# A four-input attention and LoRA kernel: the next input's norm one head pair earlier, its tiles transposed one per head pair

## The edit

- The norm of the next input (`std`) stands in pass 1, behind the statistics, and `scale_x` at the head of pass 2.
- Tiles go one per pass: tile 0 in pass 2 behind `attend`, tiles 1 to 6 in passes 3 to 8 ahead of the probabilities' transposes, with copy, filter and `x_hi` there too, and tile 7 in pass 8 behind `attend`. `x_hi` and `x_lo` of tiles 0 and 7 stand at the head of the pass after.
- Of the values' half 1, block 0 and block 1 stand in pass 0 (block 1 behind the queries and keys), blocks 2 and 3 in pass 1.
- Query/key chunks are split 2 chunks ahead instead of 3 (`QK_LEAD`).

```diff
--- before.py
+++ after.py
@@ -42,7 +42,7 @@
 SUMS = 3
 
 LOW_ON_DVE_FIRST = {1, 2, 5, 8, 11, 12, 15, 19, 20, 21, 23, 25, 29, 35, 36, 37, 40, 42, 46, 47}
-LEAD, SLOW_LEAD, KEEP_LEAD = 5, 3, 2
+LEAD, SLOW_LEAD, QK_LEAD, KEEP_LEAD = 5, 3, 2, 2
 LAG = 3
 
 SIDE = [
@@ -64,7 +64,8 @@
 ]
 
 FILL = {HP: 2, HP + 1: 3, HP + 2: 3}
-TURNS = {3: (0, 1), 4: (2, 3), 5: (4, 5), 6: (6,), 7: (7,)}
+TURN_FIRST = {3: 1, 4: 2, 5: 3, 6: 4, 7: 5, 8: 6}
+TURN_LAST = {2: 0, 8: 7}
 
 
 def slot_order(b, turn):
@@ -237,7 +238,7 @@
     def ahead(self, k):
 
         upto = k
-        while upto + 1 < len(CHUNKS) and upto < k + (LEAD if CHUNKS[upto + 1][0] == "conv" else SLOW_LEAD):
+        while upto + 1 < len(CHUNKS) and upto < k + {"conv": LEAD, "qk": QK_LEAD}.get(CHUNKS[upto + 1][0], SLOW_LEAD):
             upto += 1
         return upto
...
@@ -402,52 +403,59 @@
                     put("store", b - 1, 2, 2)
             self.settle()
             for i in range(HP + LAG):
+                head, first, last = 1 <= i <= HP, None, None
+                if more:
+                    first, last, late = TURN_FIRST.get(i), TURN_LAST.get(i), TURN_LAST.get(i - 1)
                 if i >= LAG:
                     self.project_wo(b, i - LAG)
-                turns, before = TURNS.get(i, ()) if more else (), TURNS.get(i - 1, ()) if more else ()
-                for kt in before[:1]:
-                    put("x_hi", b + 1, kt)
+                if more and i == 2:
+                    for t in range(TB):
+                        put("scale_x", b + 1, t)
+                if more and late is not None:
+                    put("x_hi", b + 1, late)
+                    put("x_lo", b + 1, late)
+                if first is not None:
+                    self.turn_x(b + 1, first)
+                    put("copy_x", b + 1, first)
+                    put("filter_x", b + 1, first)
+                    put("x_hi", b + 1, first)
                 if 2 <= i < HP + 2:
                     self.turn_prob(b, i - 2)
-                if 1 <= i <= HP:
+                if head:
                     self.scores(b, i - 1)
                     put("exp", b, i - 1, 0, 0)
                 if 2 <= i < HP + 2:
                     self.attend(b, i - 2)
-                for kt in turns:
-                    self.turn_x(b + 1, kt)
-                if 1 <= i <= HP:
+                if last is not None:
+                    self.turn_x(b + 1, last)
+                if head:
                     put("exp", b, i - 1, 0, 1)
                     put("normalise", b, i - 1, 0)
-                for kt in before[:1]:
-                    put("x_lo", b + 1, kt)
-                for kt in before[1:]:
-                    put("filter_x", b + 1, kt)
-                if 1 <= i <= HP:
+                if first is not None:
+                    put("x_lo", b + 1, first)
+                if head:
                     put("exp", b, i - 1, 1, 0)
                     put("exp", b, i - 1, 1, 1)
-                for kt in turns:
-                    put("copy_x", b + 1, kt)
-                if 1 <= i <= HP:
                     put("normalise", b, i - 1, 1)
+                if last is not None:
+                    put("copy_x", b + 1, last)
                 if i < 2 and more:
                     for t in (2 * i, 2 * i + 1):
                         put("x_stats", b + 1, t)
-                if i == 2 and more:
+                if i == 1 and more:
                     self.std("ln1", b + 1, 0, TB)
-                    for t in range(TB):
-                        put("scale_x", b + 1, t)
-                for kt in before[1:]:
-                    put("x_hi", b + 1, kt)
-                for t in ([0], range(1, TB), [])[min(i, 2)]:
-                    self.project_v(b, 1, t)
+                if i == 0:
+                    self.project_v(b, 1, 0)
+                elif i == 1:
+                    self.project_v(b, 1, 2)
+                    self.project_v(b, 1, 3)
                 if i < HP:
                     self.project_qk(b, i, 0)
                     self.project_qk(b, i, 1)
-                for kt in before[1:]:
-                    put("x_lo", b + 1, kt)
-                for kt in turns[:1]:
-                    put("filter_x", b + 1, kt)
+                if i == 0:
+                    self.project_v(b, 1, 1)
+                if last is not None:
+                    put("filter_x", b + 1, last)
                 if i == 0 and b and more:
                     for t in (TB - 2, TB - 1):
                         put("load_x", b + 1, t)
```

## What the kernel has to compute

```python
x = x + _layernorm(attn(_layernorm(x)))
x = x + _layernorm(lora_moe(_layernorm(x)))

# attn: conv of 3 taps, 1024 -> 768 columns, cut into q, k, v of 256 columns each
# 16 heads of 64 columns, causal softmax inside blocks of 128 rows
qh = einsum('btd,dhe->bthe', q, wq) + bq        # kh, vh alike
p = softmax(where(causal, scores, -1e9))
o = einsum('bhqk,bkhe->bqhe', p, vh)
out = (einsum('bqhe,hed->bqd', o, wo) + bo) @ proj_w + proj_b
```

## Where the time went without the edit

| | |
|---|---|
| three runs | 898.05, 899.24, 900.9 us (median 899.24) |
| profiled execution | 902.95 us, its span 900.8 us |
| TensorE products (PE) | 771.0 us busy, 86% of the span |
| VectorE (DVE) | 597.1 us, 66% |
| ScalarE (ACT) | 390.2 us, 43% |
| POOL | 343.1 us, 38% |
| mean granted TensorE clock | 0.93 of 2.4 GHz |

### One profiled run, no edit

How to read it: one execution, slowest core, us unless ns; L and a number is a source line. 1 busy time by engine, 2 the same in 40 slices (tenths; PEclk the granted TensorE clock), 3 DMA queues, 4 the chain that set the end, 5 groups by cost and what they waited for, 6 DMA issues and landing times.

```text
span 900.8 us, 14541 instructions
## 1 busy us (share of the span) xinstructions
PE 771.0 (86%) x5136; PEld 681.6 (76%) x5136; DVE 597.1 (66%) x1656; ACT 390.2 (43%) x958; POOL 343.1 (38%) x316
## 2 busy tenths in 40 slices
PE   2589878888999998888999998888999998997492
PEld 1489857676988987667989987767989987785381
DVE  5999834678487276688486375678486373564947
ACT  3444345566424325566424335566424325553132
POOL 2566653466555420245445320255445320211000
PEclk9879989898999999898999999898999899999756
DMA  7258963224695587111595586211585474223002
GB/s 223 87 205 270 353 238 129 95 99 151 207 361 204 188 289 272 60 58 36 183 318 198 196 302 241 71 48 36 205 305 203 158 267 162 80 97 117 0 1 93
DMA packets 104056, 153.29 MB, mean 170 GB/s; under 512 B 7344, under 2 KB 75952, under 8 KB 103984
## 3 DMA queue, kind: packets, MB, share of 16 engines
q1 hardware_dynamic: 93744, 120.90, 39.9%
q10 hardware_dynamic: 10240, 31.46, 9.2%
HBM read 120.88 MB, written 31.46 MB: 169 GB/s over the span
## 4 chain that ended last, share of the span: by engine, by line
PE 39%; DVE 27%; ACT 10%; issue 6%; POOL 4%; DMA 3%; ACTq 0%; DVEq 0%; POOLq 0%; SPq 0%
PE bank L760 8%; PE bank L761 7%; PE bank L762 7%; PE bank L856 4%; PE bank L894 4%; ACT prob L1010 4%; PE bank L837 3%; DVE work L1263 2%; DVE v L1254 2%; DVE stats L1256 2%; DVE prob_t L1235 2%; DVE prob L1219 2%; PE bank L887 2%; DMA w_pair<-kept_pairs 1%; ACT v L929 1%
## 5 line engine op out<-in xcount | busy, mean ns | idle before, releaser
L760 PE MATMUL bank<-f_hi,w_pair 128*128 128x256 f32 x768 | 223.0, 290 | 15.2 <-DVE f_lo L1142 7.1
L761 PE MATMUL bank<-f_lo,w_pair 128*128 128x256 f32 x768 | 218.8, 285 | 0.0
L762 PE MATMUL bank<-f_hi,w_pair 128*128 128x256 f32 x768 | 218.2, 284 | 0.0
L1382 POOL TENSOR_TENSOR w_pair<-raw,w_pair 128x512 fp32r<-128x512 f32 (+1 forms) x111 | 154.2, 1398 | 139.6 <-ACT w_pair L960 139.4
L760 PEld LDWEIGHTS bank<-f_hi,w_pair 128*128 128x128 f32 x768 | 149.0, 194 | 19.9 <-DVE f_lo L1142 8.6
L1393 POOL TENSOR_TENSOR prob<-prob,rtotal 128x512 f32<-128x512 f32 x64 | 79.6, 1248 | 214.9 <-DVE rtotal L1227 214.9
L761 PEld LDWEIGHTS bank<-f_lo,w_pair 128*128 128x128 f32 x768 | 149.1, 194 | 0.5
L762 PEld LDWEIGHTS bank<-f_hi,w_pair 128*128 128x128 f32 x768 | 148.4, 193 | 0.0
L1010 ACT ACTIVATE prob<-prob,ntop 128x128 f32<-128x128 f32 x256 | 99.3, 391 | 77.4 <-DVE ntop L1223 77.3
L960 ACT ACTIVATE w_pair<-raw 128x512 fp32r<-128x512 f32 (+1 forms) x120 | 71.5, 610 | 67.9 <-PE bank L762 44.2
L837 PE MATMUL bank<-k_t,q_t 64*128 64x128 f32 x512 | 60.4, 304 | 21.7 <-ACT q_t L1005 17.9
(11 more groups left out here) (128 smaller groups left out, 1511.3 us busy)
## 6 DMA issues: line engine op xcount, KB each, us to landing
w_pair<-kept_pairs SPq DMA_DIRECT2D x120, 512.0 KB, 4.6
raw<-conv_w SPq DMA_DIRECT2D x96, 256.0 KB, 4.2
kept_pairs<-w_pair ACTq DMA_DIRECT2D x40, 512.0 KB, 4.0
work<-x SPq DMA_DIRECT2D x32, 512.0 KB, 6.5
out<-work ACTq DMA_DIRECT2D x16, 512.0 KB, 4.3
w_pair<-kept_pairs SPq DMA_DIRECT2D x24, 256.0 KB, 3.1
v<-conv_w SPq DMA_DIRECT2D x12, 256.0 KB, 4.4
kept_pairs<-w_pair ACTq DMA_DIRECT2D x8, 256.0 KB, 2.8
```

What stands on the lines that cost most here:

```text
L760: pe.matmul(dst, w_h, m_h, start=start, stop=False)
L761: pe.matmul(dst, w_h, m_l, start=False, stop=False)
L762: return pe.matmul(dst, w_l, m_h, start=False, stop=stop)
L1382: pool.tensor_tensor(lo, raw_of(k)[:, 0:n], hi.bitcast(F32), ALU.subtract).then_inc(*split_low_pool.now(k))
```

## On the chip

New time over old: 0.9908, so faster.

| | before | with the change |
|---|---|---|
| median | 898.68 us (4 runs) | 890.49 us (4 runs) |
| a second comparison | 898.48 us (17 runs) | 888.69 us (6 runs) |
| ratio, 95% interval | | 0.9908 [0.9879, 0.9937]; 0.9904 [0.9884, 0.9923] |
| profiled execution | 902.95, span 900.8 | 893.23, span 891.3; the second 888.45, span 886.3 |

The change makes the kernel faster by 0.9 to 1.0%, 8 to 10 us (by the wider interval 0.6 to 1.2%), where 3.9 were forecast.

A forecast was written before the change was run, and what follows sets the result against it. Input 1's head stage is held by hand-overs, with no engine full. Input 0 -1.9, inputs 1 and 2 0.2 each, input 3 -2.4, together -3.9 on the median 899.24: 895.3, range 886 to 903.

The forecast's parts named there:

- second rival: TensorE's wait ahead of the last products is short enough or partly filled: three clock drops fewer, 888.1; chance 0.14.
- Input 0's start: Value copies go ahead of the later weight split; S0, the first head's scores, starts at 135.5 instead of 141.10: -5.6.
- Values and norm: Inputs 1 and 2: S1, the second head's scores, later behind the norm's chain, +1.5; input 3, without norm, -2.4.
- S1 to S3: Second to fourth head's scores: 0 in inputs 1 and 2 (ends -2 and +2.4); input 0 +2.3 for POOL's splits.
- S3 to S7: Fourth to eighth head's scores, one tile a head: 9.81 us, -7.6 in inputs 1 and 2; 10.80, -5.9 in input 0.
- first rival: VectorE's half of the filter stretches to 2.09 in every head: 905.3, slower by 0.7%; chance 0.15.
- The last tile: Inputs 0 to 2: tile 7's filter and split delay the last products with v, +3.9, clock drop +2.4: +6.3 each.
- S0's 0.5: The second block of values moves ahead of S0, the first head's scores, which is later by 0.5.
- fourth rival: The later split gives nothing: ScalarE waits at the next split instead, with q_t behind it: 900.9; chance 0.12.
- The third: Rival: the clock drops once more an input, between S1 and S3: 2 x 2.4, 900.1; chance 0.12.

The follow-up runs named there:

- run 3: The changed kernel with block 1 of the values back in the second pass, behind the exponentials: 888.97 us, ratio 0.9886.
- run 1: The changed kernel with query/key chunks split 3 chunks ahead again: 895.37 us, ratio 0.9957.
- run 5: The changed kernel with 4 transposes of the last head's probabilities issued five times in inputs 0 to 2, inside the last wait: 884.96 us, ratio 0.9848.
- run 2: The kernel before with query/key chunks split 2 ahead, nothing else: 895.21 us, ratio 0.9967.
- run 8: The changed kernel with the second pass's statistics moved into VectorE's pause behind the first head's masks: 885.48 us; with the last f_lo behind the probabilities' copy too, 873.4.
- run 9: The changed kernel with last f_lo behind the probabilities' copy, statistics early, and values' block 1 back in the second pass for inputs 0 to 2: 873.83 us, 0.9721.

## Review

### Why the prediction was right in direction and short in size

895.3 was forecast, with a range of 886 to 903; 890.5 and 888.7 came. That is near the 888.1 of the second rival (the clock stays up), but not by its way: the clock fell behind the last tile in all three inputs, in both profiles. By the forecast's own steps, from the profiles (before; the change's two; what the forecast's difference gives):

| us | before | change, two profiles | forecast |
|---|---|---|---|
| input 0: S0 after the first query/key load's issue | 19.40 | 16.55, 14.11 | 13.8 |
| input 0, S0 to S7 | 84.86 | 80.66, 80.71 | 82.3 |
| input 1, S0 to S7 | 82.43 | 76.33, 75.74 | 75.8 |
| input 2, S0 to S7 | 82.60 | 75.72, 76.22 | 76.0 |
| input 3, S0 to S7 | 63.51 | 60.42, 60.45 | 60.6 |
| S7 to the next S0, input 0 | 120.05 | 125.15, 125.02 | 126.9 |
| the same, input 1 | 118.56 | 123.96, 123.63 | 125.4 |
| the same, input 2 | 121.16 | 123.90, 124.08 | 128.0 |

- **Input 0's start, -5.6.** Right: -5.3 in the second profile. The sum starts the queries' and keys' products at the end of POOL's split, so their wait for it, 1.74 to 2.69 us, is in the number, though the text doesn't name it. What the sum leaves out is the clock drop that follows in the worse case, in which only 2.9 are gained.
- **Values and norm.** S1 is 11.82 after S0, behind the keys, against 12.4 forecast: the norm's chain takes 2.7 us (352.62 to 355.33), not 3.35. Input 3 gains 3.1 against 2.9. The forecast had the wait with its drop ahead of S1 and put it down to the norm alone. That moving block 1 empties TensorE there was not in the working; run 3 shows that it takes back about what input 3 gains.
- **S1 to S3.** 0 was forecast and 0.6 and -0.2 came in inputs 1 and 2 of the first profile; in input 0 +3.1 against +2.3.
- **S3 to S7.** 9.81 a head was forecast for inputs 1 and 2; 9.93 came. The filter's halves take 0.43 and 0.83 there, and from its start to the copy it is 1.10 as taken, so the first rival fell. In **input 0** the forecast took 2.09 for the filter and 10.80 a head, 43.2 in all; 41.3 and 41.6 came, three heads of about 10.1 and one of 11.06 in the first profile. This step was 1.6 to 1.9 us too dear. The row behind 2.09 is one in which the filter's second half began 1.2 us before the end of a split on POOL. With the lead undone, as in run 1, that is nearly met (10.65 a head); the later split, which the working had weighed only for the start, changes how much of POOL's split is left when the filter starts.
- **The last tile, +6.3.** Start 12.87 after S7 against 13.0, idle 3.55 against 4: right. The clock drop was mis-sized: 2.4 forecast, some 1.7 measured (run 5). With S0's 0.5 the gap should be 6.8 longer. Against the gaps of run 2, in which TensorE's order is that of before (118.79, 118.74, 118.23), it is 5.7 on average (6.3, 5.1 and 5.8). So this term was some 1.1 too dear, three times.

Input 0's heads as a whole (S0 to S7) were forecast 1.6 us too long and the last tile three times 1.1: 4.9 us, of the 4.3 to 5.9 by which the change gained more than forecast. The profiled pair differs by more still, since two gaps of before's profile (120.05 and 121.16) are 1.3 and 2.9 us longer than the same ones in run 2. In each of the two the clock is at its lower level for 3.4 us more than there (293.1 to 296.5, and 695.9 to 702.7 against 690.9 to 694.3), which at half speed is at most 1.7 us each. The fourth rival (the later split gives nothing) is refuted by runs 1 and 2. The third came true in part: between S1 and S3 the clock falls once more in some inputs and profiles (570.8 to 574.2 in input 2). The second didn't come about, but run 5 makes it happen and gives its price: some 5.1 us, where the forecast had 7.2.

The prediction read its rows wrongly where it said that the filter is stretched only beside POOL's splits. In all 14 profiles a half of the filter that starts while a POOL instruction runs, POOL's own filter half included, ends 0.28 to 0.29 us after that instruction (610 halves, 0.44 to 1.5 us long; the two exceptions started less than 0.07 us behind POOL). A half that starts first takes 0.41 to 0.44. The Trainium skill (GPSIMD Engine Reference, Key points) has POOL contend with VectorE instructions that have two SBUF inputs. The traces agree, and they show what sets the size: what is left of POOL's instruction when VectorE's starts. The forecast's 1.10 has one such wait in it, as in the change, input 1:

```profile
390.28 0.42 DVE L1145 TENSOR_TENSOR filt<-xt 128x256 f32<-128x256 f32 x1 [1.72 <-ACT xt L952]
390.32 0.85 POOL L1382 TENSOR_TENSOR filt<-xt 128x256 f32<-128x256 f32 x1 [1.07 <-ACT xt L952]
390.62 0.83 DVE L1146 TENSOR_TENSOR filt<-xt 128x256 f32<-128x256 f32 x1
```

The first half starts 0.04 ahead of POOL's and takes 0.42, the second starts beside it and ends 0.28 after it. The 1.10 came out right since the change has the same order.

### What to carry to other kernels

A wait has two prices, the idle time and the slower clock behind it; look for both, and where the wait itself can't go, for work to put into it. When a step is moved ahead of others on an in-order engine, look at what it waits for itself: f_lo, which waited for f_hi, held a copy that was ready, and letting the copy pass it was worth 14.6 us in three inputs. Removing a wait only helps if nothing else sets the same instant: S1 was set by the keys whether or not the value copy was early. And when two engines get in each other's way, look at which instruction starts first and how much of it is left, not at the lengths alone.

### What the runs showed of the hardware that was not expected

- How long the clock stays down differs at the same place: after the last wait of 3.55 us it was down from about 434.2 to 437.7 in input 1 and from 632.2 to 639.0 in input 2.
- It doesn't take a wait of 3.5 us, and the length of the last wait alone doesn't tell: behind 1.98 or 1.99 us at S1 (run 8, with waits of 0.91 and 0.37 a little ahead of it in input 1) the clock fell in all three inputs, behind 1.82 us at the end of the heads (run 5) in none, and not behind 2.03 us for tile 1's copy in input 1 of run 9. In the change's first profile it fell after the 1.88 us ahead of S2 in input 2 and not after 1.72 in input 1.
- A VectorE instruction of the same form took 0.43, 0.51 or 1.18 us: it ended 0.28 us after the POOL instruction that was running when it started, and took 0.43 where none was.
- The program reaches the same instruction up to 2.1 us sooner or later from one execution to the next (122.00 and 119.90), so places are better compared by distances inside a profile than by their times.
